# Two layers of a four-layer convolution-block kernel in one program region, the second's front issued within the first's last entry

## The chip, the cores and the metric

The kernel runs on one core of one Trainium2 chip. The metric is the time of one execution of the whole program on the device, in microseconds (us), lower is better; the number given is the median of several runs. A profile is one execution taken by the hardware profiler, and all times in its views are counted from the start of its span.

## The reference

The input is a batch of 8 images, 256 channels of 32 x 32 pixels, float32. Four layers follow each other, each with the shape of the input. In short, with x as 256 channels by 1024 pixels of one image:

```
layer 0:  n = groupnorm(groupnorm(x) + pos_emb);  gate = sigmoid(small 3-layer conv of the first norm)
          8 attention heads of width 32 on n, 2 heads of width 128 with gated queries
          y = out(feed_forward(concat(heads)));   x1 = groupnorm(y) + x
layer 1:  h = groupnorm(x1);  q, k, v = wq h + bq, wk h + bk, wv h + bv
          a = softmax(q^T k / 16);  x2 = wp (v a^T) + bp + x1
layer 2:  covariance pooling, Newton-Schulz square root, channel gates, batch norm, relu, residual
layer 3:  attention with 32-wide queries and keys, gamma * out + x3
```

What matters here is that layer 1 of image n needs only layer 0's result of image n: its first image can be worked on while layer 0 is busy with the last one.

## The kernel before, in words

`program` calls `layer0`, `layer1`, `layer2` and `layer3` one after the other. Each opens memory of its own and a `nc.Block()`, a program region with one instruction list for each engine: SyncE (SP, which issues most transfers), GpSimd (POOL), ScalarE (ACT), TensorE (PE) and VectorE (DVE). The lists run freely against each other and are ordered by semaphores alone, written out by hand: `Signal.at(n, k)` is the count that a semaphore has after step k of entry n, and `Slots` hands out PSUM tiles to named jobs in a fixed order (`wait_free` before TensorE fills a tile, `wait_full` before another engine reads it, `wait_drained` where all readers must be done). A region ends when all its lists have ended, and SP's list ends with a wait for the last store (`sp.wait_ge(stored.sem, 16 * (B + 1))`). Only then does the next region begin. The layers pass their result through a tensor in device memory (`between`).

In layers 0 and 1 an entry is one image. Seven entries run in a hardware loop (`Fori(0, B - 1)`), with parts of the next image's front issued between the instructions of the present one (`follows` is True); the eighth, `entry(B - 1, False)`, stands behind the loop and has nothing to issue ahead.

An entry of layer 0 (lines 206 to 1244) goes through the maxima of the first four small heads (`group_max`), then sixteen steps of scores, exponentials and products for the eight small heads (`steps`), then sixteen steps for the two big heads (`big_steps`: `big_scores`, `big_pv`; each is six passes at L972, two at L973 and four at L981). During the big heads VectorE divides the heads' outputs by their sums (`normalize`: reciprocal L1176, multiplication L1179), and GpSimd adds up the exponentials (`add`, L574). Behind them comes the tail: the sums of the last head (`big_den`, L826), the hidden layer (`hidden`, L996, first three quarters of the input, then the last), tanh (L790), the output products (L1066), their evacuation (L795), and the closing norm: moments (L159), the average over groups by TensorE (`stat(n, 2, "stat_post")`, L835), the power and the small steps on GpSimd (`scaling`, L548 to L551), scale and shift on ScalarE (`affine`, L694), the residual addition on GpSimd (L630) and the store (SP, L503). With a following entry, TensorE's list has that entry's projections q0, k0, q1 and values between the parts of this tail. Early in an entry SP moves the rows of maxima (`row`, L427) to where the scores read them.

Layer 1 (lines 1247 to 1689) begins with what comes once: SP loads the first image, the weights, the vectors and the constants (L1345, L1358 to L1360); GpSimd fills constant tiles; TensorE multiplies the output weights into the values' weights (`fused`, L1582, L1585); ScalarE and VectorE split all weights into a rounded high part and a rest (L1462, L1464, L1674, L1676), since products are taken as three passes of high and low parts (`split_product`, L1483). Then comes the front of image 0: moments, average (`stat`, L1477), power (`rstd`, L1372), scale and shift to h and its two parts (`normed`, L1420, L1609, L1613), and four projections `project` (q0, q1, k0, k1) with their evacuation (L1427, L1428, L1432) and rests (L1377 on GpSimd for queries, L1618 on VectorE for keys). An entry of layer 1 then makes the values (`values(n, 0)`), the maxima (L1514), scores, exponentials (L1450) and products. Its list on ScalarE, cut:

```
act.wait_ge(w_in.sem, 48)
...
act.activation(whi[:, 0:2], wraw[:, 0:2], ACT.Copy)
act.wait_ge(fused.sem, 1)
act.activation(whi[:, 2], po[0]...)
normed(0)
project(0)
with act.Fori(0, B - 1) as n:
    entry(n, True)
entry(B - 1, False)
```

## Time and profile before

| | |
|---|---|
| median of 3 runs | 3772.16 us (3768.08 to 3776.65) |
| the profiled execution, its own time | 3772.01 us |
| span of the profile, first to last instruction | 3770.3 us |
| mean granted TensorE clock, share of full | 0.952 |
| TensorE busy | 3319.9 us, 88% |
| VectorE busy | 2396.6 us, 64% |
| GpSimd busy | 1534.1 us, 41% |
| ScalarE busy | 1402.9 us, 37% |

The busy shares are averages over four layers with different limits; what a change at one place is worth is read at that place. The first transfers of layers 1, 2 and 3 are issued at 2245.86, 2943.75 and 3199.48 us. In a timeline row stand the start, the time until the last of the merged instructions ends, engine, line, operation, output and inputs by the program's names, shapes, count and, in brackets, how long the engine had been idle and what ended that. PEld is TensorE's weight load. A matrix product of 512 columns in float32 stands as two passes.

### The profile page before, as it was taken

The page shows a single profiled execution, that of the slowest core. Times are in us where ns is not written, and L with a number is a line of the kernel's source. Part 1 is how long each engine was busy: PE and PEld are TensorE (multiplying, and loading weights), DVE is VectorE, ACT ScalarE, POOL GpSimd, SP SyncE. Part 2 cuts the span into 40 slices and gives each one's busy share as a digit, 9 for nine tenths or more (in the row PEclk, how much of TensorE's full clock was granted, in tenths as well). Part 3 has the DMA queues.
Part 4 walks back from the last instruction along what each step waited for, and adds up shares of the span by engine and source line. Part 5 has one row for each costly group of instructions (what it writes and reads, how often), then busy time and mean ns, then how long its engine had stood idle before and what let it go on. Part 6 is the DMA issues. An engine that isn't in the chain of part 4 may idle for free. (4 is left out here: it accounts for less than half of the span.)

```text
span 3770.3 us, 40647 instructions
## 1 busy us (share of the span) xinstructions
PE 3319.9 (88%) x13808; PEld 1989.7 (53%) x13808; DVE 2396.6 (64%) x2086; ACT 1402.9 (37%) x1487; POOL 1534.1 (41%) x805
## 2 busy tenths in 40 slices
PE   4999999999999999998999968999999695677876
PEld 2444454454454454454454437777777585455554
DVE  2766666666666666666567636777777515366766
ACT  1452542542643633534534522222222222244343
POOL 1563462562662743644544622433333102133434
PEclk8999999999999999999999989999999898798988
DMA  3433423423514604514414410000000202000000
GB/s 92 111 98 88 107 76 101 112 56 101 134 33 108 150 10 124 140 29 118 122 49 101 107 46 12 22 33 33 22 22 11 106 1 105 25 23 34 26 29 34
DMA packets 70808, 259.46 MB, mean 69 GB/s; under 512 B 12384, under 2 KB 16480, under 8 KB 63200
## 3 DMA queue, kind: packets, MB, share of 16 engines
q1 hardware_dynamic: 54624, 173.23, 14.7%
q0 software_dynamic: 16000, 83.89, 10.7%
q8 instruction: 101, 1.65, 0.2%
q14 instruction: 83, 0.68, 0.1%
HBM read 48.15 MB, written 33.55 MB: 22 GB/s over the span
## 5 line engine op out<-in xcount | busy, mean ns | idle before, releaser
L1156 DVE TENSOR_REDUCE l_mcol<-l_slot 128x1 f32<-128x1024 f32 x640 | 769.1, 1222 | 397.6 <-PE l_slot L826 394.6
L685 ACT ACTIVATE l_probs<-l_slot 128x1024 f32<-128x1024 f32 x640 | 631.1, 1023 | 553.0 <-PE l_slot L826 313.9
L826 PE MATMUL l_slot<-l_stack 96*128 96x512 f32 (+2 forms) x2304 | 743.9, 445 | 75.3 <-ACT l_probs L685 31.5
L574 POOL TENSOR_TENSOR l_sums<-l_sums,l_probs 128x1024 f32<-128x1024 f32 x256 | 661.6, 2584 | 114.7 <-ACT l_probs L685 103.4
L826 PEld LDWEIGHTS l_slot<-l_stack 96*128 96x128 f32 (+2 forms) x2304 | 401.1, 193 | 489.3 <-ACT l_probs L685 174.3
L938 PE MATMUL l_out<-l_probs,l_v 128*32 128x512 f32 x2048 | 270.9, 604 | 0.0
L972 PE MATMUL l_slot<-l_stack 128*128 128x512 f32 x768 | 254.7, 440 | 0.0
L981 PE MATMUL l_out<-l_probs,l_v 128*128 128x512 f32 x512 | 241.6, 594 | 1.4 <-ACT l_probs L685 1.4
L2276 POOL TENSOR_TENSOR l_sum<-l_sum,l_probs 128x1024 f32<-128x1024 f32 x48 | 120.4, 2508 | 212.9 <-ACT l_probs_hi L2335 212.9
L574 POOL TENSOR_TENSOR l_sums<-l_probs 128x1024 f32<-128x1024 f32 x48 | 114.5, 2386 | 224.7 <-ACT l_probs L685 196.0
L1388 POOL TENSOR_TENSOR l_acc<-l_acc,l_probs 128x1024 f32<-128x1024 f32 x48 | 135.4, 2821 | 149.5 <-ACT l_probs L1450 149.5
L972 PEld LDWEIGHTS l_slot<-l_stack 128*128 128x128 f32 x768 | 140.5, 188 | 84.4 <-issue 60.0
L548 POOL TENSOR_TENSOR l_small<-l_small,l_minus_half 128x2 f32<-128x2 f32 x24 | 17.0, 710 | 380.5 <-DVE l_small L197 380.5
L1633 DVE TENSOR_TENSOR l_probs_lo<-l_probs,l_probs_hi 128x1024 fp32r<-128x1024 f32 x64 | 163.5, 2555 | 2.2
L1450 ACT ACTIVATE l_probs<-l_slot 128x1024 f32<-128x1024 f32 x64 | 65.7, 1027 | 266.5 <-PE l_slot L1527 231.7
L2503 DVE TENSOR_TENSOR l_probs_lo<-l_probs,l_probs_hi 128x1024 fp32r<-128x1024 f32 x64 | 110.2, 1723 | 74.2 <-ACT l_probs_hi L2335 74.1
L593 POOL TENSOR_TENSOR l_qm_km<-l_qm_km,l_combined 128x1024 fp32r<-128x1024 f32 x32 | 75.5, 2359 | 165.4 <-ACT l_combined L733 165.4
L981 PEld LDWEIGHTS l_out<-l_probs,l_v 128*128 128x128 f32 x512 | 95.3, 188 | 78.8 <-issue 64.1
L883 PE MATMUL l_slot<-l_w,l_sh 128*128 128x512 f32 x256 | 120.2, 602 | 16.9 <-DVEq L1151 14.4
L1483 PE MATMUL l_out<-l_probs_hi,l_v_hi 128*128 128x512 f32 x256 | 104.7, 409 | 27.1 <-DVE l_probs_lo L1633 27.1
L2378 PE MATMUL l_out<-l_probs_hi,l_v_hi 128*128 128x512 f32 x256 | 111.7, 436 | 16.9 <-DVE l_probs_lo L2503 12.0
L587 POOL DMA_DIRECT2D l_sums<-l_probs x96 | 84.8, 883 | 89.5 <-DMA l_sums<-l_probs 57.7
(283 smaller groups left out, 6053.0 us busy)
## 6 DMA issues: line engine op xcount, KB each, us to landing
l_stack<-l_probs SPq DMA_DIRECT2D x384, 128.0 KB, 2.8
l_sums<-l_probs POOLq DMA_DIRECT2D x48, 1024.0 KB, 7.0
l_x<-x SPq DMA_DIRECT2D x32, 1024.0 KB, 4.9
l_sums<-l_probs POOLq DMA_DIRECT2D x48, 512.0 KB, 5.0
l_stack<-l_combined SPq DMA_DIRECT2D x16, 1024.0 KB, 6.8
l_stack<-l_qm_km SPq DMA_DIRECT2D x16, 1024.0 KB, 4.8
l_sums<-l_probs SPq DMA_DIRECT2D x8, 1024.0 KB, 4.6
l_combined<-x SPq DMA_DIRECT2D x8, 1024.0 KB, 6.0
```

The source lines that it names most:

```text
L574: pool.tensor_tensor(dst, dst if t > 1 else pr[:, tile_at[hd, 0] % RING], pr[:, tile_at[hd, t] % RING], ALU.add)\
L685: act.activation(pr[:, e % RING], slots.tile(f"s_{hd}_{t}")[:], ACT.Exp, scale=scale).then_inc(exped.sem, 1)
L826: mm = pe.matmul(out, l, r[:, h * HALF:(h + 1) * HALF], start=i == 0, stop=i == len(left) - 1)
L883: mm = pe.matmul(slots.tile(job)[:, i * 2 * C:(i + 1) * 2 * C], sh[:, c, t * P:(t + 1) * P], wv[:, c], start=c == 0, stop=c == CK - 1)
L938: mm = pe.matmul(po[j * HD:(j + 1) * HD, h * HALF:(h + 1) * HALF], v[:, t, at:at + HD], pr[:, tile_at[heads[g][j], t] % RING, h * HALF:(h ...
L972: pe.matmul(out, keys[i][:, t * P:(t + 1) * P], queries[l][:, cols], start=k == 0, stop=False)
L981: mm = pe.matmul(out, v[:, t, C + b * P:C + (b + 1) * P], p_, start=t == 0, stop=t == NT - 1)
L1156: dve.tensor_reduce(mcol[:, i, t:t + 1], slots.tile(job)[:], AX.X, ALU.max).then_inc(slots.free_sem(job), 1)
L1388: pool.tensor_tensor(acc[:], pr[:, 0] if t == 1 else acc[:], pr[:, t % RING], ALU.add).then_inc(added.sem, 1)
L1633: dve.tensor_tensor(plo[:, t % SPLITS], pr[:, t % RING], phi[:, t % SPLITS].bitcast(F32), ALU.subtract).then_inc(split.sem, 1)
L2276: pool.tensor_tensor(acc[:], pr[:, 0] if t == 1 else acc[:], pr[:, t % RING], ALU.add).then_inc(added.sem, 1)
L2378: mm = pe.matmul(out, left[c][l], right[c][r], start=first and i == 0, stop=last and i == len(passes) - 1)
```

## The change

All layers now take their memory from one arena at fixed addresses (`Common`, `Memory`), with PSUM and the constants (`cst`, `ones`, `first_row`, `minus_half`, `shift`) set up once and shared, and each layer function returns its five lists as functions (`Layer`) in place of opening a region. Layers 0 and 1 share one region: each engine runs the first's list, then the second's. Layer 1's one-time work and the front of its image 0 are cut into parts (`begin_sync`, `begin_gpsimd`, `begin_scalar`, `begin_tensor`, `begin_vector`), which layer 0 issues inside `entry(B - 1, False)`:

- SP: image 0, weights and vectors, behind the stack fill and ahead of the rows of maxima. The memory is that of layer 0's own input, position and projection weights, which the last entry no longer reads.
- TensorE: the fused weights behind big step 3 and the average behind big step 8; q0 ahead of the hidden layer, q1 between its two parts, k0 ahead of the output products, k1 behind the closing average. Layer 1's tiles for these are layer 0's third slot and its output tile.
- ScalarE: weight parts behind the exponentials of big steps 3 and 6, h behind that of 13; evacuation of q0 ahead of tanh, q1 behind it, k0 behind the outputs' evacuation, k1 behind the closing norm.
- VectorE: moments ahead of the first `normalize`, weight rests and the norm's small steps behind the second, h and its rest behind the third; k0's rest ahead of the closing moments, k1's behind them.
- GpSimd: the power behind the second big head's addition 2, the queries' rests ahead of `scaling(2, n)`.

Layer 0's store is now waited for by layer 1: by SP ahead of its entries, and by ScalarE ahead of the first exponential. Layers 2 and 3 keep regions of their own and load no constants. The diff, without changes of indentation and cut to its core:

```diff
+    begin_after = {3: "fused", 8: "stat"}
+    begin_after_exp = {3: "w_hi", 6: "fused", 13: "h"}
...
+            else:
+                slots.wait_full(sp, n, "c2")
+                sp.wait_ge(stored.sem, stored.at(0, 16))
+                begin(sp)
                 for hd in heads[0][:-1]:
...
-            sp.wait_ge(stored.sem, 16 * (B + 1))
...
                     if t:
                         add(n, bigs[b], t, acc[:, b])
+                if not follows and (b, t) == (1, 2):
+                    begin(pool, "rstd")
...
+            else:
+                begin(pool, "query_rests")
                 scaling(2, n)
...
+                elif i in begin_after_exp:
+                    begin(act, begin_after_exp[i])
...
+            else:
+                begin(act, "q0")
...
+            else:
+                begin(act, "q1")
                 for c in range(CK):
                     slots.wait_full(act, n, f"o{c}")
                     act.activation(fin[:, c], slots.tile(f"o{c}")[:], ACT.Identity, bias=hvec[:, 5 + c:6 + c]).then_inc(slots.free_sem(f"o{c}"), 1)
...
+            else:
+                begin(act, "k0")
                 act.wait_ge(gn[2][1].sem, gn[2][1].at(n, 4))
                 for c in range(CK):
                     affine(2, n, fin, fin, c, acts)
+            if not follows:
+                begin(act, "k1")
...
+                if not follows and i in begin_after:
+                    if i == min(begin_after):
+                        slots.wait_drained(pe, n, "den_g1")
+                    begin(pe, begin_after[i])
                 big_den(n, 1)
...
+            else:
+                begin(pe, "q0")
                 pe.wait_ge(vecs.sem, vecs.done(n, "norm_2"))
                 hidden(n, range(2 * CK - 1))
...
+            else:
+
+                pe.wait_ge(acts.sem, acts.done(n, f"po{G + BIG - 1}"))
+                begin(pe, "q1")
                 pe.wait_ge(vecs.sem, vecs.done(n, "norm_3"))
                 hidden(n, [2 * CK - 1])
...
+            else:
+                begin(pe, "k0")
...
+            else:
+                begin(pe, "k1")
+                for job in ("o0", "o1", "stat_post"):
+                    slots.wait_drained(pe, n, job)
...
+            else:
+                begin(dve, "moments")
                 normalize(n, 0, "den_g0")
...
                 normalize(n, 1, "den_g1")
+            if not follows:
+                begin(dve, "w_lo")
+                begin(dve, "affine")
                 normalize(n, 2, "den_big0")
+            if not follows:
+                begin(dve, "h")
...
+            else:
+                begin(dve, "k0")
                 slots.wait_drained(dve, n, "o0")
                 slots.wait_drained(dve, n, "o1")
...
                 group_moments(dve, n, fin, stats, small[2], gn[2][0])
                 group_variance(dve, n, small[2], gn[2][0], slots, "stat_post", EPS)
+            if not follows:
+                begin(dve, "k1")
...
+    slots = Slots(sems, nc, "l1", common.psum[2:4], slot_jobs,
...
+    po = common.psum[:CK]
...
+    def begin_sync(sp):
+        load(sp, 0)
+        sp.dma_start(wraw[:], w1.rearrange("p (a c m) -> p a c m", a=4, c=CK)).then_inc(w_in.sem, 16)
+        sp.dma_start(vec[:], v1.rearrange("p (a c) -> p a c", c=CK)).then_inc(w_in.sem, 16)
+        sp.sem_inc(stored.sem, 16)
...
+        sp.wait_ge(before.sem, before.at(B - 1, 16))
...
+    def begin_gpsimd(pool, part):
+        if part == "rstd":
+            pool.sem_inc(added.sem, RING)
+            pool.sem_inc(res_ready.sem, CK)
+            rstd(pool, 0)
+        else:
+            query_rests(pool, 0)
...
+    def begin_scalar(act, part):
+        if part == "w_hi":
+            act.wait_ge(w_in.sem, 32)
+            act.activation(whi[:, 0:2], wraw[:, 0:2], ACT.Copy).then_inc(w_hi_set.sem, 1)
+        elif part == "fused":
+            act.wait_ge(fused.sem, 1)
+            act.activation(whi[:, 2], slots.tiles[0][:, 0:CK * C].rearrange("p (c m) -> p c m", c=CK), ACT.Copy).then_inc(w_hi_set.sem, 1)
+        elif part == "h":
+            leading_h(act, 0)
+        else:
+            leading_qk(act, 0, part)
...
+            act.wait_ge(before.sem, before.at(B - 1, 16))
                 for t in range(NT):
...
+    def begin_tensor(pe, part):
+        if part == "fused":
+            pe.wait_ge(w_in.sem, 32)
+            product, moved_bias = slots.tiles[0][:, 0:CK * C], slots.tiles[0][:, CK * C:CK * C + CK]
+            for c in range(CK):
+                for m in range(CK):
+                    pe.matmul(product[:, c * C:(c + 1) * C], wraw[:, 2, m, c * P:(c + 1) * P], wraw[:, 3, m], start=m == 0, stop=m == CK - 1)
+            for c in range(CK):
+                for m in range(CK):
+                    mm = pe.matmul(moved_bias[:, c:c + 1], wraw[:, 3, m, c * P:(c + 1) * P], bv[:, m:m + 1], start=m == 0, stop=m == CK - 1)
+            mm.then_inc(fused.sem, 1)
+        elif part == "stat":
+            pe.wait_ge(w_set.sem, 3)
+            slots.open(pe)
+            pe.sem_inc(exped.sem, NT)
+            pe.sem_inc(pv_done.sem, SPLITS)
+            stat(pe, 0)
+        else:
+            project(pe, 0, part)
...
+    def begin_vector(dve, part):
+        if part == "moments":
+            moments(dve, 0)
+        elif part == "w_lo":
+
+            dve.wait_ge(w_hi_set.sem, 1)
+            dve.tensor_tensor(wlo[:, 0:2], wraw[:, 0:2], whi[:, 0:2].bitcast(F32), ALU.subtract).then_inc(w_set.sem, 1)
+            dve.wait_ge(w_hi_set.sem, 2)
+            dve.tensor_tensor(wlo[:, 2], slots.tiles[0][:, 0:CK * C].rearrange("p (c m) -> p c m", c=CK), whi[:, 2].bitcast(F32),
+                              ALU.subtract).then_inc(w_set.sem, 1)
+
+            dve.tensor_tensor(out_bias[:], slots.tiles[0][:, CK * C:CK * C + CK], bp, ALU.add).then_inc(w_set.sem, 1)
+        elif part == "affine":
+            dve.wait_ge(w_set.sem, 3)
+            dve.sem_inc(split.sem, RING)
+            dve.sem_inc(po_read.sem, CK)
+            affine(dve, 0)
+        elif part == "h":
+            normed(dve, 0)
+        else:
+            key_rest(dve, 0, int(part[1]))
+
...
-    layer0(nc, sems, x, between[0], w0, w0_last, v0, pos_emb, const)
-    layer1(nc, sems, between[0], between[1], w1, v1, const)
-    layer2(nc, sems, between[1], between[2], w2, v2, const)
-    layer3(nc, sems, between[2], out, w3, v3, const)
+    common = Common(nc, sems)
+    first = layer0(nc, sems, common, x, between[0], w0, w0_last, v0, pos_emb, const)
+    second = layer1(nc, sems, common, first.stored, between[0], between[1], w1, v1)
+    third = layer2(nc, sems, common, between[1], between[2], w2, v2)
+    fourth = layer3(nc, sems, common, between[2], out, w3, v3)
+
+    with nc.Block() as block:
+        @block.sync
+        def _(sp):
+            first.sync(sp, second.begin_sync)
...
+    for layer in (third, fourth):
+        with nc.Block() as block:
+            block.sync(layer.sync)
```

## Rows read from the trace of the kernel before

**Rows 1.** Two stretches of the stages view: us, busy us of each engine, granted clock.
```profile
2136.00:2203.00 67.00, 66.90 (x250) 38.93 (x251) 25.84 (x7) 21.80 (x23) 33.38 (x14) 1.00 0.04 8
...
2246.00:2267.00 21.00, 4.83 (x18) 4.03 (x18) 9.60 (x21) 4.03 (x4) 2.11 (x6) 0.58 0.30 107
```

**Rows 2.** Timeline of the join: start us, us, instruction, count, idle before and releaser.
```profile
2232.28 0.59 PE L835 MATMUL l_slot<-l_small,l_cst 128*128 128x4 f32 x2 [4.60 <-DVE l_small L168]
...
2233.73 0.71 POOL L548 TENSOR_TENSOR l_small<-l_small,l_minus_half 128x2 f32<-128x2 f32 x1 [32.83 <-DVE l_small L197]
...
2235.30 2.37 ACT L694 ACTIVATE l_qm_km<-l_qm_km,l_small 128x1024 f32<-128x1024 f32 x2 [6.47 <-POOL l_small L551]
...
2241.38 0.40 SPq L503 DMA_DIRECT2D x<-l_qm_km  x1
...
2245.86 0.39 SPq L1345 DMA_DIRECT2D l_x<-x  x1
...
2254.17 3.69 PE L1582 MATMUL l_out<-l_w_raw 128*128 128x256 f32 x8 [21.30 <-DMA l_cst<-const]
...
2263.43 1.54 DVE L1609 TENSOR_SCALAR l_h<-l_x,l_small 128x1024 f32<-128x1024 f32 x2
...
2267.35 0.50 PEld L1483 LDWEIGHTS l_slot<-l_h_hi,l_w_hi 128*128 128x128 f32 x2 [6.27 <-issue]
...
2271.79 0.42 PEld L1483 LDWEIGHTS l_slot<-l_h_hi,l_w_hi 128*128 128x128 f32 x2
...
2277.39 0.42 PEld L1483 LDWEIGHTS l_slot<-l_h_hi,l_w_hi 128*128 128x128 f32 x2
...
2280.19 0.41 PEld L1483 LDWEIGHTS l_out<-l_w_hi,l_h_hi 128*128 128x128 f32 x2
...
2283.29 2.06 PE L1514 MATMUL l_slot<-l_k_hi,l_q_hi 128*128 128x512 f32 x8
```

**Rows 3.** Timeline of the first layer's last entry, from its big heads on.
```profile
2179.02 2.34 POOL L574 TENSOR_TENSOR l_sums<-l_sums,l_probs 128x1024 f32<-128x1024 f32 x1 [1.18 <-ACT l_probs L685]
...
2182.41 6.55 DVE L1176 RECIPROCAL l_combined<-l_combined 128x1024 f32<-128x1024 f32 x1 [24.99 <-ACT l_combined L650]
...
2186.76 1.02 ACT L685 ACTIVATE l_probs<-l_slot 128x1024 f32<-128x1024 f32 x1 [2.54 <-PE l_slot L973]
...
2189.00 2.33 DVE L1179 TENSOR_TENSOR l_combined<-l_combined 128x1024 f32<-128x1024 f32 x1
...
2200.96 1.98 PE L826 MATMUL l_slot<-l_sums,l_ones 128*128 128x512 f32 x4
...
2218.85 8.83 PE L1066 MATMUL l_slot<-l_msh_h,l_w_f 128*128 128x512 f32 x16 [2.17 <-DVE l_msh_h L1221]
```

**Rows 4.** Timeline elsewhere: prices of the same or similar instructions.
```profile
1880.54 0.28 PE L835 MATMUL l_slot<-l_small,l_cst 128*128 128x4 f32 x2
...
1961.58 7.03 PE L1066 MATMUL l_slot<-l_msh_h,l_w_f 128*128 128x512 f32 x16
...
2257.69 0.95 PE L1585 MATMUL l_out<-l_vec,l_w_raw 128*128 128x1 f32 x8
...
2277.82 1.12 ACT L1432 ACTIVATE l_k_hi<-l_slot,l_vec 128x1024 fp32r<-128x1024 f32 x1 [0.68 <-PE l_slot L1483]
...
2278.97 1.28 DVE L1618 SCALAR_TENSOR_TENSOR l_k_lo<-l_slot,l_vec,l_k_hi 128x1024 fp32r<-128x1024 f32 x1 [11.74 <-ACT l_k_hi L1432]
...
2964.54 1.89 PE L1911 MATMUL l_chain<-l_xt 128*128 128x256 f32 x8
```

**Rows 5.** Timeline: first exponential of the second layer; maxima rows of the first's last entry.
```profile
2300.58 1.02 ACT L1450 ACTIVATE l_probs<-l_slot 128x1024 f32<-128x1024 f32 x1
...
2001.36 23.26 SPq L427 DMA_DIRECT2D l_stack<-l_neg_max_tiles  x3
...
2025.79 3.97 PE L826 MATMUL l_slot<-l_stack 97*128 97x512 f32 x8 [0.49 <-DVE l_mcol L1156]
```

**Rows 6.** Groups by line, ScalarE, whole span: count, busy us, mean ns, idle before.
```profile
L806 ACT ACT_TABLE_LOAD x1 | 1.3, 1283 | 19.1 <-PE l_slot L1084 19.1
```

More of the change, by code:

```diff
@@ L1 @@
-from contextlib import ExitStack
+from dataclasses import dataclass
+import math
 import concourse.bass as bass
@@ new lines, in layer0, with sig @@
+    sb = Memory(nc, common.base, "l0_", 2368)
+    def sig(name, per, granted=0):
+        return Signal(sems, nc, "l0_" + name, per, granted)
+    vec = sb("vec", [P, v0.shape[1]])
+    hvec = sb("half_vec", [P, 8])
+    mcol = sb("mcol", [P, G * HG + BIG, NT])
+    neg_tiles = sb("neg_max_tiles", [NT, ROW_RING, P], F32R)
+    stats = sb("stats", [P, CK, NHALF, 6])
+    small = [sb(f"small{i}", [P, 12, CK]) for i in range(3)]
+    wf2 = sb("w_f2", [P, CK, C])
+    v = sb("v", [P, NT, 2 * C])
+    acc = sb("sums", [P, HG, N])
@@ new lines, in scalar @@
+        act.wait_ge(w_in.sem, 80)
+        act.wait_ge(fused.sem, 1)
+        act.activation(wf2[:], slots.tiles[0][:, 0:CK * C].rearrange("p (c m) -> p c m", c=CK), ACT.Copy).then_inc(wf2_set.sem, 1)
+        act.wait_ge(halved.sem, 3)
+        first_norm(0)
+        for layer in (1, 2, 3):
+            gate_net(0, layer)
+        for job in ("q0", "k0", "q1"):
+            hi(0, job)
+        extra(0, "v0")
+        extra(0, "v1")
+        with act.Fori(0, B - 1) as n:
+            entry(n, True)
@@ new lines, in stat, with split_product @@
+    def stat(pe, n):
+        slots.wait_free(pe, n, "stat")
+        pe.wait_ge(gn_step.sem, gn_step.at(n, 5))
+        pe.matmul(slots.tile("stat")[:, 0:2 * CK], gmean, small[:, GN_MEAN:GN_SQUARE + 1], start=True, stop=True).then_inc(slots.full_sem("stat"), 1)
+    def split_product(pe, out, left, right, first, last):
+        passes = [(l, r, c) for l, r in ((0, 0), (1, 0), (0, 1)) for c in range(len(left))]
+        for i, (l, r, c) in enumerate(passes):
+            mm = pe.matmul(out, left[c][l], right[c][r], start=first and i == 0, stop=last and i == len(passes) - 1)
+        return mm
@@ L2143, in layer3, with row @@
-def layer3(nc, sems, x_in, x_out, w3, v3, const):
+                product(u, f"z{i}", T, Z)
+        def row(u, k, column, matrix, step):
+            job = f"row{k}"
+            slots[u].wait_free(pe, job)
+            pe.wait_ge(vecs[u].sem, vecs[u].done(0, step))
+            for c in range(CK):
+                mm = pe.matmul(slots[u].bank[:, 0:C], cols[:, u, column, c:c + 1].broadcast_to([P, P]), mats[:, u, matrix, c],
+                               start=c == 0, stop=c == CK - 1)
+            mm.then_inc(slots[u].full_sem, 1)
@@ new lines, in second_layers @@
+        def second_layers(h):
+            own = slots[h * HALF_B]
+            own.wait_free(pe, "second")
+            for a in range(2):
+                for c in range(CK):
+                    mm = pe.matmul(own.bank[:, (a * CK + c) * HALF_B:(a * CK + c + 1) * HALF_B], w2t[:, a, c * P:(c + 1) * P],
+                                   hidden[0:R, h, a], start=True, stop=True)
+            mm.then_inc(own.full_sem, 1)
+        for u in range(B):
+            pe.wait_ge(acts[u].sem, acts[u].done(0, f"z{ITERS - 2}"))
+            product(u, "t2", Z, Y)
```

3491 lines of the change are left out of this document (1700 added, 1791 removed).

## The prediction

> **What bounds the kernel now.** The page's chain of waits reaches back only to the start of the fourth layer (each region's end stops it), so for this change I read the stages of the span around the place where the first layer ends and the second begins, then the timeline there, then the timeline of the first layer's last entry. The stages show the two kinds of time [rows 1]: in the 67 us in which the last entry's big heads run, TensorE is busy for 66.9 us at full clock and is the bound; in the 21 us after the region change it is busy for 4.8 us, at a granted clock of 0.58. The timeline says what the empty time is [rows 2]. The average that closes the first layer's last norm is multiplied at 2232.28. Behind it come the power on GpSimd, two normalisations on ScalarE, two additions on GpSimd and the store, issued at 2241.38. The next region's first transfer is issued at 2245.86, 4.5 us later. TensorE waits until 2254.17 for the last of four loads, fuses the second layer's output weights into its values, waits for the norm, and begins the projections at 2267.35. The second layer's own work, its maxima, begins at 2283.29. So from the closing norm to the first maximum 2283.3 - 2232.3 = 51.0 us go by, and nothing of it but the norm, the additions and the store belongs to the first layer.
>
> The profiled execution took 3772.01 us by its own clock (span 3770.3 us, 1.7 us outside it); the median of the three runs is 3772.16 us, so the sum below, made against 3772.0, is also one against the median. About 0.2%, 7.5 us, is what a measurement of this kernel can tell from no change.
>
> **The change part by part.** It removes one region change and takes the second layer's first loads, weight split, norm and four projections (q0, q1, k0, k1) out of the 51 us into the first layer's last entry, between instructions that are already there. What is left behind the closing norm, and what the moved work costs where it now stands, is the whole sum.
>
> *What is left.* Behind the closing average (0.59 us) TensorE has k1 and the first half of the values. TensorE stood idle before, so I price k1 as the first projection was after the last idle time: 2271.79 - 2267.35 = 4.4 us; the values took 2283.29 - 2280.19 = 3.1 us [rows 2]. Together 8.1 us. In parallel, ScalarE's normalisations end at 2235.30 + 2.37, 5.4 us behind the average; then k1's evacuation, 1.12, and VectorE's rest of it, 1.28 [rows 2, 4]: 7.9 us. Both end at 8.1 us, so 51.0 - 8.1 = 42.9 us go. If TensorE stays at the lower of its two clocks through both, k1 takes twice its 2.8 us at full clock (2280.19 - 2277.39) and the values 6.2: 12.4 us. That is the far end.
>
> *Fused weights and the average inside the big heads.* TensorE is saturated there, so they cost what they take. The product is 8 passes of 256 columns: 1.89 us at full clock by the third layer's like row; the bias product took 0.95 at the lower clock and at most that at the higher, I take 0.7 [rows 4]. With the 0.28 us average: 2.9 us. The ends are 2.6 (half of the 3.69 + 0.95 measured at the lower clock, plus the average) and 4.9 us (all of it).
>
> *q0 and q1* stand among the hidden layer's products, where TensorE is never out of work: 2.8 us each, 5.6 us.
>
> *k0* stands in front of the output products. There TensorE waited 2.17 us for VectorE [rows 3]; k0 fills that, and 2.8 - 2.2 = 0.6 us stay. The ends are 0 and 2.8 us.
>
> *The output products* took 8.83 us behind that wait, and 7.03 in the entry before, where a projection filled the same place [rows 3, 4]. With no idle time ahead of them they should run at the higher clock throughout: -1.8 us, at worst 0.
>
> *k0's evacuation and rest* stand on ScalarE behind the last output's evacuation and on VectorE ahead of the closing moments. They are on the path: 1.12 + 1.28 = 2.4 us.
>
> The closing average thus comes 2.9 + 5.6 + 0.6 - 1.8 + 2.4 = 9.7 us later, and **the sum is 9.7 - 42.9 = -33.2 us: 3738.8, rounded 3739 us.** With every cost at its kind end, 2.6 + 5.6 + 0 - 1.8 + 2.4 = 8.8, the gain is 34.1 us, 3738; with every cost at the other end, 4.9 + 5.6 + 2.8 + 0 + 2.4 = 15.7, and the late clock, it is 51.0 - 12.4 - 15.7 = 22.9 us, 3749.
>
> *What I cost at nothing, and its cover.* ScalarE's three weight and norm pieces stand between exponentials, each of which waits 2.54 us for TensorE [rows 3]; the largest is the two normalisations, 2.37 us by the same shape. VectorE's moments, weight rests and norm go into its idle time: 25.0 us before the reciprocal at 2182.41 alone. The norm needs GpSimd's power, which stands behind the addition of 2179.02; with the average that gives the reciprocal a start some half a microsecond later than the shift of 2.9. From there 6.55 + 2.33, and the rescaled input and its rests as they took before (2267.35 - 2263.43 = 3.9): ready at about 2182.4 + 2.9 + 0.5 + 12.8 = 2198.6. TensorE comes to q0 after the sums of 2200.96, at 2205.8, so 7 us lie between. If that cover went, every microsecond would be TensorE's. GpSimd's query rests have 32.8 us of idle time before 2233.73.
>
> On SP's queue two large loads and a small one now stand ahead of the last entry's rows of maxima, first issued at 2001.36; the same loads took 2254.17 - 2245.86 = 8.3 us to land, so the row lands by about 2011. Scores use it from 2025.79 [rows 5]; 14 us of cover. Dropped constant loads and memsets in the later layers, and the changed addresses, I take as 0.
>
> *The added wait.* ScalarE now waits for the first layer's last store before the second layer's first exponential, and all later work on ScalarE stands behind it. The store is issued 9.1 us behind the closing average and was over within 4.5; the first exponential comes 17.3 us behind the first maximum (2300.58) [rows 2, 5], so 25 behind the average. The wait costs nothing.
>
> *A rule that speaks against it.* ScalarE's list now has Copy and Identity between Exp and Tanh in new places. The trace has one table load in the whole span, 1.28 us at the very start [rows 6], with these functions already mixed, so I take none. The Trainium skill, ScalarE: Activation LUTs, section What ACT_TABLE_LOAD costs, puts every switch to a different set at about 2.66 us with its drain. If the seven new pieces each switched, the sum by that figure would be about 19 us worse, as an estimate from the page; by the row's own 1.28 it would be 9 us worse, by the trace 0.
>
> **The rivals.** *Late operand.* The norm's small steps slip behind the rest of GpSimd's additions, up to the one that ends with the sums at 2200.96. Then the chain of 12.8 us and the power end near 2217.5, and q0 waits some 12 us: 3751. Against it: the power is written in behind the third addition of five more.
>
> *Maxima behind the store.* If the values or maxima, not only the exponentials, come after the store, they start at 9.1 + 4.5 + 3.1 = 16.7 us behind the average instead of 8.1: 3747.5. The code puts the wait behind both.
>
> *No effect.* The region changes that stay, or a wait I overlook, hold the second layer as before: 3772. Against it: the 8.3 us of loads and the 4.5 us of the region change have no reader left.
>
> *Slower.* Merging the programs makes the table loads return in the loops, at the first Exp and the first Tanh of each entry on ScalarE. At 1.28 us [rows 6] it takes 33.2 / 1.28 = 26 of them on the path to eat the gain; two in each of the 24 entries of the first, second and fourth layers would be 61 us, 3800. For it: the compiler places these loads, and the program's outline is new. Against it: the loops and the functions are the same, and there is one load now.
>
> **How the numbers follow.** The forecast, with its own range of 3736 to 3749, has 0.75; the late operand 0.08; the maxima behind the store 0.08; no effect 0.05; slower 0.04. The range takes in the worst sum and the two milder rivals, and some 4 us that the runs scatter about their median: 3731 to 3751. Faster by over 0.2% are the first three, 0.91; the same 0.05; slower 0.04.
>
> **What would show it.** In the new profile there should be some 8 us between the closing average and the first maximum, TensorE working through the big heads with the fused product among them, no wait before q0, the output products near 7.0 us, the closing moments 2.4 us behind the output's evacuation, and the first exponential not released by the store. A wait of TensorE for the norm's rests before q0, values slower than 3.1 us, or a second table load would prove a step wrong.

## The result and the profile after

| | before | changed |
|---|---|---|
| median, first measurement | 3774.36 us, 4 runs | 3737.59 us, 4 runs (3735.97 to 3741.09) |
| median, second measurement | 3773.71 us, 9 runs | 3737.54 us, 5 runs (3730.12 to 3742.50) |
| profiled execution, span | 3770.3 us | 3739.4 us |

The ratio is 0.9906 with a 95% interval of 0.9889 to 0.9924, and 0.9906 (0.9890 to 0.9921) the second time: between 29 and 42 us faster. The forecast was 3739.

Whole executions scatter by some 10 us, so the join itself is compared inside each profile, from the store of the entry before the last one to the second layer's first maximum. In two profiles of before that took 2283.29 - 1984.12 = 299.2 and 300.2 us, in two of the changed kernel 2249.70 - 1982.84 = 266.9 and 265.6: 33.4 us less. From the first maximum to the end of the span nothing can be told apart: 1487.0 and 1494.6 us before, 1489.7 and 1492.3 after.

The rows below are read in the order of the prediction. First the timeline of the changed kernel in the last entry's big heads, which answers to the prices of [rows 4] and the exponentials of [rows 3].

```profile
2156.46 1.89 PE L1581 MATMUL psum<-l_w_raw 128*128 128x256 f32 x8
...
2158.19 0.95 PE L1584 MATMUL psum<-l_vec,l_w_raw 128*128 128x1 f32 x8
...
2161.12 1.02 ACT L739 ACTIVATE l_probs<-psum 128x1024 f32<-128x1024 f32 x1 [5.15 <-PE psum L1036]
```

The fused product takes 1.89 us and the bias product 0.95; the next exponential waits 5.15 us for TensorE where those of [rows 3] wait 2.54. The two cost 2.6 us together, and the average's product is another 0.28.

The timeline of the same kernel, from the norm's rest to k0:

```profile
2196.11 4.54 DVE L1693 TENSOR_TENSOR l_h_lo<-l_h,l_h_hi 128x1024 fp32r<-128x1024 f32 x2
...
2199.82 3.04 POOL L625 TENSOR_TENSOR l_sums<-l_sums,l_probs 128x1024 f32<-128x1024 f32 x1 [0.25 <-ACT l_probs L739]
...
2202.91 1.98 PE L889 MATMUL psum<-l_sums,common_ones 128*128 128x512 f32 x4 [0.80 <-POOL l_sums L625]
...
2204.33 1.03 PE L1561 MATMUL psum<-l_h_hi,l_w_hi 128*128 128x512 f32 x2
...
2207.52 10.46 PE L1059 MATMUL psum<-l_combined,l_w 128*128 128x512 f32 x24
...
2220.60 3.59 PE L1059 MATMUL psum<-l_combined,l_w 128*128 128x512 f32 x8
```

The rests of h are ready at 2196.11 + 4.54 = 2200.65. q0 begins at 2204.33 with no wait, while the sums' product ahead of it still runs (until 2204.89). So the operand is there, 3.7 us early. But the sums' product itself waits 0.80 us for GpSimd's last addition. While VectorE rescales the input and takes its rests, three additions take 2.92, 3.30 and 3.04 us; in before's profile the same three take 2.35 to 2.39, and the sums' product follows there without a wait.

The timeline of the join, which answers to [rows 2]; the last row is the second layer's first exponential [rows 5]:

```profile
2227.44 2.34 POOL L1456 TENSOR_TENSOR l_q_lo<-l_q,l_q_hi 128x1024 fp32r<-128x1024 f32 x1 [15.17 <-ACT l_q L1502]
...
2227.66 3.19 DVE L1306 SCALAR_TENSOR_TENSOR l_msh_h<-l_qm_km,l_msh_h 128x1024 f32<-128x1024 f32 x1
...
2230.91 3.70 PE L1141 MATMUL psum<-l_msh_h,l_w_f 128*128 128x512 f32 x8 [0.51 <-DVE l_msh_h L1306]
...
2234.65 1.12 ACT L855 ACTIVATE l_qm_km<-psum,l_half_vec 128x1024 f32<-128x1024 f32 x1 [0.60 <-PE psum L1141]
...
2236.81 1.28 DVE L1698 SCALAR_TENSOR_TENSOR l_k_lo<-psum,l_vec,l_k_hi 128x1024 fp32r<-128x1024 f32 x1 [5.95 <-ACT l_k_hi L1504]
...
2238.01 2.46 DVE L215 BATCH_NORM_STATS2 l_stats<-l_qm_km 128x6 f32<-128x512 f32 x4
...
2241.34 0.59 PE L898 MATMUL psum<-l_small,common_cst 128*128 128x4 f32 x2 [6.73 <-DVE l_small L224]
...
2241.80 1.20 PE L1561 MATMUL psum<-l_h_hi,l_w_hi 128*128 128x512 f32 x2
...
2246.74 0.39 PE L1561 MATMUL psum<-l_w_hi,l_h_hi 128*128 128x256 f32 x2
...
2249.70 2.06 PE L1611 MATMUL psum<-l_k_hi,l_q_hi 128*128 128x512 f32 x8
...
2250.55 0.40 SPq L556 DMA_DIRECT2D x<-l_qm_km  x1
...
2266.97 1.02 ACT L1537 ACTIVATE l_probs<-psum 128x1024 f32<-128x1024 f32 x1
```

The output products wait 0.51 us in their middle, for VectorE. VectorE's product there, L1306, takes 3.19 us, while GpSimd works on a query rest; the other fifteen instructions of this line in the span take 1.22 to 1.23. From the last output's evacuation, over at 2235.77, k0's evacuation and rest hold the closing moments until 2238.01. Behind the closing average (2241.34) come k1 (4.9 us) and the values (3.0), and the first maximum is 8.36 us behind it where it was 51.0. The store is issued 0.85 us after that maximum; the first exponential begins at 2266.97 with nothing in brackets, long after the store's landing (its median is 4.5 us from issue).

The stages view of those 8.36 us (busy us of TensorE, its weight load, VectorE, ScalarE and GpSimd, then the granted clock):

```profile
2241.34:2249.70 8.36, 8.36 (x39) 7.16 (x39) 1.77 (x4) 3.50 (x3) 5.23 (x6) 0.70 0.00 0
```

TensorE has no idle time left there, at a granted clock of 0.70. And the groups by line of ScalarE, whole span, which answer to [rows 6]:

```profile
L870 ACT ACT_TABLE_LOAD x1 | 1.3, 1283 | 18.4 <-PE psum L1163 18.4
```

One table load, as before.

### The profile page after: what moved, and what is told of

Same layout as the page of the kernel before. It is cut to its first block and busy times, and to the rows that moved or that the text cites. A ratio compares the mean times of both kernels' runs of the same rounds, so it can differ in the third digit from the quotient of the medians.

```text
span 3739.4 us, 40628 instructions
## 1 busy us (share of the span) xinstructions
PE 3314.9 (89%) x13808; PEld 1992.9 (53%) x13808; DVE 2402.2 (64%) x2086; ACT 1403.4 (38%) x1487; POOL 1526.8 (41%) x798
## 5 line engine op out<-in xcount | busy, mean ns | idle before, releaser
L1234 DVE TENSOR_REDUCE l_mcol<-psum 128x1 f32<-128x1024 f32 x640 | 769.8, 1222 | 398.2 <-PE psum L889 395.2
L739 ACT ACTIVATE l_probs<-psum 128x1024 f32<-128x1024 f32 x640 | 631.2, 1024 | 554.0 <-PE psum L889 317.0
L889 PE MATMUL psum<-l_stack 96*128 96x512 f32 (+2 forms) x2304 | 744.1, 445 | 75.8 <-ACT l_probs L739 33.2
L889 PEld LDWEIGHTS psum<-l_stack 96*128 96x128 f32 (+2 forms) x2304 | 400.2, 192 | 490.6 <-ACT l_probs L739 181.3
L1001 PE MATMUL psum<-l_probs,l_v 128*32 128x512 f32 x2048 | 270.9, 604 | 0.0
L1035 PE MATMUL psum<-l_stack 128*128 128x512 f32 x768 | 252.9, 437 | 0.0
L1044 PE MATMUL psum<-l_probs,l_v 128*128 128x512 f32 x512 | 241.9, 595 | 1.4 <-ACT l_probs L739 1.4
L1035 PEld LDWEIGHTS psum<-l_stack 128*128 128x128 f32 x768 | 140.3, 188 | 82.9 <-issue 59.5
L1537 ACT ACTIVATE l_probs<-psum 128x1024 f32<-128x1024 f32 x64 | 65.8, 1028 | 262.8 <-PE psum L1624 262.8
L946 PE MATMUL psum<-l_w,l_sh 128*128 128x512 f32 x256 | 120.2, 602 | 17.0 <-DVEq L1229 14.4
L1561 PE MATMUL psum<-l_probs_hi,l_v_hi 128*128 128x512 f32 x256 | 106.0, 414 | 28.6 <-DVE l_probs_lo L1736 28.6
L2443 PE MATMUL psum<-l_probs_hi,l_v_hi 128*128 128x512 f32 x256 | 111.7, 436 | 18.0 <-DVE l_probs_lo L2567 12.6
```

Of the source, the lines that this page charges most:

```text
L739: act.activation(pr[:, e % RING], slots.tile(f"s_{hd}_{t}")[:], ACT.Exp, scale=scale).then_inc(exped.sem, 1)
L889: mm = pe.matmul(out, l, r[:, h * HALF:(h + 1) * HALF], start=i == 0, stop=i == len(left) - 1)
L946: mm = pe.matmul(slots.tile(job)[:, i * 2 * C:(i + 1) * 2 * C], sh[:, c, t * P:(t + 1) * P], wv[:, c], start=c == 0, stop=c == CK - 1)
L1001: mm = pe.matmul(po[j * HD:(j + 1) * HD, h * HALF:(h + 1) * HALF], v[:, t, at:at + HD], pr[:, tile_at[heads[g][j], t] % RING, h * HALF:(h ...
L1035: pe.matmul(out, keys[i][:, t * P:(t + 1) * P], queries[l][:, cols], start=k == 0, stop=False)
L1044: mm = pe.matmul(out, v[:, t, C + b * P:C + (b + 1) * P], p_, start=t == 0, stop=t == NT - 1)
```

## The experiments

All edits are made on the changed kernel. The table holds, in us, the time of each and three stretches of its profile: from the seventh store to the closing average, from there to the first maximum, and their sum. Kernels of one group ran beside each other, with their own runs of the kernel before; medians of different groups are compared by the ratio.

| kernel | median | ratio to before, 95% interval | to the average | to the maximum | sum |
|---|---|---|---|---|---|
| before, two profiles | 3771.26 | 0.9993 (0.9983 to 1.0003) | 248.2, 247.6 | 51.0, 52.6 | 299.2, 300.2 |
| changed, two profiles | 3737.54 | 0.9906 (0.9890 to 0.9921) | 258.5, 257.6 | 8.4, 8.1 | 266.9, 265.6 |
| all parts behind the entry | 3767.46 | 0.9993 (0.9982 to 1.0003) | 244.8 | 49.4 | 294.2 |
| projections behind | 3737.03 | 0.9913 (0.9896 to 0.9929) | 249.0 | 15.9 | 265.0 |
| k0's evacuation first | 3734.49 | 0.9905 (0.9889 to 0.9921) | 255.7 | 7.8 | 263.5 |
| k1 first | 3733.27 | 0.9906 (0.9892 to 0.9921) | 257.6 | 6.1 | 263.7 |
| k0's evacuation and k1 first | 3728.49 | 0.9885 (0.9870 to 0.9900) | 254.8 | 4.0 | 258.8 |
| fused product twice | 3740.10 | 0.9919 (0.9905 to 0.9933) | 260.3 | 8.3 | 268.6 |
| values behind the store | 3744.68 | 0.9928 (0.9913 to 0.9943) | 257.8 | 18.8 | 276.7 |
| wait filled | 3727.98 | 0.9881 (0.9864 to 0.9897) | 258.8 | 8.5 | 267.4 |
| both first, wait filled | 3724.28 | 0.9870 (0.9852 to 0.9889) | 255.6 | 6.3 | 261.9 |

### All parts behind the entry

Is it the region or the place? On every engine the begin parts are collected and issued behind the whole of the first layer's list.

```diff
-            first.tensor(pe, second.begin_tensor)
+            parts = []
+            first.tensor(pe, lambda pe, part: parts.append(part))
+            for part in parts:
+                second.begin_tensor(pe, part)
```

> One program region, the new memory layout and the new loops are kept, but the second layer's loads, weight split, norm and all four projections stand behind the whole of the first layer's last entry on each engine, as before the change. My theory, that the gain is work covered by the last entry: the closing average comes where it came before, and only the 4.5 us between the store's issue and the first load, and up to 1 us for the constant that is not loaded again, fall away: 3767 to 3770 us, with 45 to 47 us from the closing average to the first maximum. Rival, that the region change itself held the second layer: about 3738 us as in the changed kernel. Side question, whether the second layer's steady entries take 82.5 us as in the changed kernel's profile (then layout or program outline makes them slower) or 81.8 as before.

Timeline of this kernel at the join:

```profile
2222.05 0.59 PE L898 MATMUL psum<-l_small,common_cst 128*128 128x4 f32 x2 [4.60 <-DVE l_small L224]
...
2231.14 0.40 SPq L556 DMA_DIRECT2D x<-l_qm_km  x1
...
2231.58 0.47 SPq L1423 DMA_DIRECT2D l_x<-x  x1
...
2242.11 3.75 PE L1581 MATMUL psum<-l_w_raw 128*128 128x256 f32 x8 [19.46 <-DMA l_vec<-v]
...
2271.45 2.08 PE L1611 MATMUL psum<-l_k_hi,l_q_hi 128*128 128x512 f32 x8
```

The first load is issued right behind the store, 0.44 us against 4.5 before. But TensorE still waits 19.5 us for the loads, and the norm follows as it did: 49.4 us instead of 51.0. The median is 3767.46, and the ratio 0.9993 doesn't differ from no change. One region alone gives next to nothing, at most some 7 us by the interval; the rival falls. Of the 4.0 us won between the store and the first load little arrives, where 45 to 47 us had been expected in place of the 49.4: TensorE is released 10.5 us behind the first load's issue, not 8.3, as the load of the weights now takes 9.0 us to land where it took 6.9. The loads now stand right behind the store; that this is what slows them is not shown. The way to the closing average is 3 us shorter than before's, of which the output products are 1.7 (below); the rest is not explained.

### Projections behind

Loads, weights and norm stay early, the four projections with evacuations and rests go behind the closing average, on TensorE for instance:

```diff
-            else:
-                begin(pe, "q0")
...
-                begin(pe, "k1")
+                for job in ("q0", "q1", "k0", "k1"):
+                    begin(pe, job)
```

> Loads, weight split, fused product, average and norm stay in the last entry; the four projections with their evacuations and rests stand behind the closing average. My theory, that a projection among the first layer's products costs what it takes and is worth little there: the closing average comes 2.9 us later than before the change instead of 9.1, so 6.2 us earlier than in the changed kernel, and from it to the first maximum 0.6 + 15.9 = 16.5 us go by instead of 8.4 (15.9 is what the four took before the change): 2 us above the changed kernel, about 3739.5 us. If TensorE stays at the lower clock throughout, 4 x 4.9 + 3.0 = 22.6 us behind the average, about 3746. Rival, that the place of the projections is most of the gain: 3737.6 + 15.9 = 3753 us.

Timeline of this kernel, TensorE and VectorE:

```profile
2216.94 7.13 PE L1131 MATMUL psum<-l_msh_h,l_w_f 128*128 128x512 f32 x16 [2.19 <-DVE l_msh_h L1297]
...
2218.22 1.23 DVE L1297 SCALAR_TENSOR_TENSOR l_msh_h<-l_qm_km,l_msh_h 128x1024 f32<-128x1024 f32 x1
...
2228.66 0.39 PE L893 MATMUL psum<-l_small,common_cst 128*128 128x4 f32 x2 [4.59 <-DVE l_small L224]
...
2244.59 2.08 PE L1601 MATMUL psum<-l_k_hi,l_q_hi 128*128 128x512 f32 x8
```

The average comes 9 us earlier than in the changed kernel, where 6.2 had been expected, and the first maximum 15.9 us behind it: the sum is 265.0 against 266.9 and 265.6, and the median the same within the scatter. Whether q0, q1 and k0 run among the first layer's products or behind them makes no difference that these profiles show, as TensorE has to run them in either place. So of the 33 us, nearly all, 294.2 - 265.0 = 29 us, comes from the loads, the weight split and the norm. The other 5, by which all parts behind the entry is ahead of before, are not all the region's: 1.7 of them are the faster output products, and 1 to 2 more lie ahead of these, unexplained.

The first row has a second finding. The output products run in 7.13 us behind a wait of 2.19 us; in [rows 3] they took 8.83 behind the same wait, and in the second profile of before 8.79. All parts behind the entry has 7.13 behind 2.17 us too. The second row is the VectorE product for which the changed kernel's output products wait: with the query rests behind the tail it takes 1.23 us, and TensorE has no wait in the middle.

### k0's evacuation first, k1 first, and both

Two moves inside the join, alone and together:

```diff
             else:
                 begin(act, "q1")
+                begin(act, "k0")
...
-            else:
-                begin(act, "k0")
```

```diff
+            if not follows:
+                begin(pe, "k1")
             stat(n, 2, "stat_post")
...
+            if not follows:
+                begin(act, "k1")
             act.wait_ge(gn[2][1].sem, gn[2][1].at(n, 4))
```

> Only the evacuation of k0 on ScalarE moves, ahead of the two outputs' evacuations, into ScalarE's idle time. My theory, that k0's evacuation and VectorE's rest of it lie on the path ahead of the closing moments: the moments begin 2.4 us earlier and everything behind them too: about 3735.2 us, -2.4 against the changed kernel. Rival, that the closing moments or the first maximum wait for something else: no change, 3737.6.

> Only k1 moves: its matmuls ahead of the closing average, into TensorE's 6.7 us of idle time, and its evacuation ahead of ScalarE's two closing normalisations. My theory, that what is left behind the closing average is k1 and the first values in a row: the first maximum comes 4.4 to 4.9 us earlier behind the average, 3.5 us behind it instead of 8.4: about 3733 us. Rival, that k1 at the lower clock ends late enough to delay the average, or that the closing normalisations and the store then set the time: less than 1 us gained.

> k0's evacuation and k1 both moved as in the two runs before. My theory, that the two lie one behind the other on the path: their gains add, the closing moments 2.4 us earlier and the first maximum some 2.3 to 4.5 us earlier behind the average: 3731 to 3733 us. Rival, that k1 now ends behind the earlier average and only shares the gain: as k1 alone, 3733.3, or slower.

Timeline with k0's evacuation first:

```profile
2230.31 1.11 ACT L856 ACTIVATE l_qm_km<-psum,l_half_vec 128x1024 f32<-128x1024 f32 x1 [0.60 <-PE psum L1140]
...
2231.52 2.47 DVE L215 BATCH_NORM_STATS2 l_stats<-l_qm_km 128x6 f32<-128x512 f32 x4 [3.81 <-issue]
...
2234.86 0.38 PE L897 MATMUL psum<-l_small,common_cst 128*128 128x4 f32 x2 [4.59 <-DVE l_small L224]
```

The closing moments begin 0.1 us behind the last output's evacuation (2230.31 + 1.11) instead of 2.2 us, and the sum is 2 to 3 us less than in the changed kernel's two profiles. That the evacuation was on the path is shown by the trace; the ratio alone, 0.9905, wouldn't show it.

Timeline with k1 first:

```profile
2234.39 0.59 PE L898 MATMUL psum<-l_small,common_cst 128*128 128x4 f32 x2 [3.94 <-DVE l_small L224]
...
2235.66 0.79 PE L1562 MATMUL psum<-l_w_hi,l_h_hi 128*128 128x256 f32 x2 [0.68 <-DVEq L251]
...
2236.24 0.63 PE L1562 MATMUL psum<-l_w_hi,l_h_lo 128*128 128x256 f32 x2
...
2240.50 1.77 PE L1612 MATMUL psum<-l_k_hi,l_q_hi 128*128 128x512 f32 x7
```

k1 has gone, and the values begin 1.3 us behind the average, released when VectorE has read the average out of PSUM. But most of them run at the lower clock, 4.84 us instead of 3.0, and the first maximum is 6.1 us behind the average: 2 us won, where 4.4 to 4.9 were expected. Timeline with both:

```profile
2233.30 0.39 PE L897 MATMUL psum<-l_small,common_cst 128*128 128x4 f32 x2 [1.81 <-DVE l_small L224]
...
2234.70 0.40 PE L1561 MATMUL psum<-l_w_hi,l_h_lo 128*128 128x256 f32 x2
...
2237.31 2.02 PE L1611 MATMUL psum<-l_k_hi,l_q_hi 128*128 128x512 f32 x8
```

Here TensorE waited only 1.81 us ahead of the average, where it waited 3.94 with k1 alone. The values run at the upper clock, and 4.0 us separate the average and the first maximum. The two add up to 7 to 8 us in the sum, and 9 in the median, beside the changed kernel on one chip (3728.49 against 3737.54), where 3731 to 3733 had been expected. That the clock stayed up here is not a lasting gain: behind the same 1.81 us it was down in the last experiment below.

### Fused product twice

The price of an early piece in the big heads, doubled (the second copy overwrites the first):

```diff
-            for c in range(CK):
+            for c in [*range(CK), *range(CK)]:
                 for m in range(CK):
                     pe.matmul(product[:, c * C:(c + 1) * C], ...
```

> The product of the output weights and that of the bias run twice inside the big heads; nothing else changes. My theory, that TensorE is the bound there and the product costs what it takes: the closing average, and the end, come 2.6 us later: 3740 us. Rival, that it lies in idle time or delays a due exponential by more: 0, or over 5 us later.

Timeline of this kernel:

```profile
2153.02 3.62 PE L1581 MATMUL psum<-l_w_raw 128*128 128x256 f32 x16
...
2160.30 1.02 ACT L739 ACTIVATE l_probs<-psum 128x1024 f32<-128x1024 f32 x1 [7.77 <-PE psum L1036]
```

The next exponential waits 7.77 us: 2.62 more for the second copy, as 5.15 was 2.61 more than 2.54 for the first. The median is 2.6 us higher, as expected, but the two intervals overlap; the row is what shows the price. In this stretch TensorE is the bound and each piece costs itself.

### Values behind the store

The prediction's rival, made on purpose: TensorE waits for the first layer's store ahead of the values.

```diff
         def entry(n, follows):
+            pe.wait_ge(before.sem, before.at(B - 1, 16))
             values(n, 0)
```

> TensorE, too, waits for the first layer's last store, ahead of the second layer's first values; ScalarE's wait stays where it is. It is the prediction's rival of the maxima behind the store, made on purpose. If the place of the wait decides, as I hold, the values begin when the store has landed, 4.5 us behind its issue, 8 us later than now: 3745 to 3746 us. If a wait there is covered by something else, 3737.5.

Timeline of this kernel:

```profile
2246.79 0.40 SPq L556 DMA_DIRECT2D x<-l_qm_km  x1
...
2251.22 0.79 PE L1561 MATMUL psum<-l_w_hi,l_h_hi 128*128 128x256 f32 x2 [7.93 <-DMA x<-l_qm_km]
...
2256.49 1.98 PE L1611 MATMUL psum<-l_k_hi,l_q_hi 128*128 128x512 f32 x8
```

TensorE is released 4.4 us behind the store's issue, after 7.93 us of idle time, and the values then run at the lower clock (5.3 us instead of 3.0): 18.8 us from the average to the maximum, 10 more than in the changed kernel's profiles, and 3744.68 us, by the two ratios some 8 more. The wait costs nothing only because it stands behind the values and the maxima.

### Is the second layer slower? And: wait filled

In the changed kernel's profile the six periods between the second layer's stores sum to 494.7 us, in before's to 490.7. I took this for a loss caused by the new outline. Stages view, TensorE's busy us and granted clock, of two of these periods of the changed kernel:

```profile
2334.69:2418.78 84.09, 79.49 (x351) 0.96 0.07 25
2584.26:2665.49 81.23, 76.62 (x351) 1.00 0.07 26
```

Both periods do the same work; in the first, and in three others of the six, the clock is down for a while. The timeline says where (two entries, at the same place):

```profile
2560.73 0.80 PE L1561 MATMUL psum<-l_probs_hi,l_v_hi 128*128 128x512 f32 x1 [2.65 <-DVE l_probs_lo L1736]
...
2561.32 0.63 PE L1561 MATMUL psum<-l_probs_hi,l_v_lo 128*128 128x512 f32 x1
...
2643.36 0.50 PE L1561 MATMUL psum<-l_probs_hi,l_v_hi 128*128 128x512 f32 x1 [2.65 <-DVE l_probs_lo L1736]
```

TensorE waits 2.65 us for the last split of the probabilities. In one entry the products behind it run in 0.63 to 0.80 us each, which is the lower of the two levels, in the other in 0.39 to 0.50. The kernels before and changed were then profiled a second time, and ten products that nobody reads were put into that wait:

```diff
+                if follows and t == NT - 1:
+                    for _ in range(10):
+                        pe.matmul(slots.tiles[0][:, HALF:N], first_row[:], shift[:, 0:HALF], start=True, stop=True)
                 pe.wait_ge(split.sem, split.at(n, t + 1))
```

> The changed kernel as it is, for a measurement beside the others on one chip and a second profile: 3737 us. If the lower clock in the second layer's loop, seen in four or five of its steady entries in every profile of the new outline and in none of before, belongs to the outline, the six periods between its stores sum to 493 to 495 us again; if it was chance, to 490.7 as before.

> The kernel before as it is, for a second profile of its second layer. If the lower clock in the loop belongs to the new outline, the granted clock stays at its upper level there, the periods between stores are 81.8 us and six of them 490.7; if one profile of before was luck, some of them are 82.5 to 84 and the sum is 492 to 495, and the changed kernel lost nothing there.

> In the second layer's loop TensorE multiplies ten 512-column products whose result nobody reads, in the 2.65 us in which it waits for the last split of the probabilities, in the seven entries that another follows; the rest of the changed kernel stays. My theory, that this idle time is what lets the granted clock fall in the new outline, and that the fall is the second layer's loss of 4 us: the clock stays at its upper level through the loop, every period between stores is 81.3 us, their sum 487.6 instead of 494.7, and the time 5 to 7 us shorter, 3731 us. Rival, that the clock falls for another reason: sum 493 to 495 and 3737 us, or longer if the products delay the last split's.

The same view of two periods of before's second profile:

```profile
2367.98:2449.76 81.78, 77.33 (x351) 1.00 0.07 26
2449.76:2534.36 84.60, 80.13 (x351) 0.96 0.07 25
```

Its six sum to 495.1 us, and the changed kernel's, again, to 498.0. So the fall of the clock doesn't need the new outline: it comes in before too, behind the same wait (2.60 us there), and before's first profile happened to show none of it. Whether the outline makes it more frequent stays open. Of the periods in the nine profiles of the new outline without the fill, 35 of 54 took over 82.5 us, three to five in every profile; of before's twelve, two. The sums hardly differ even so, 494.3 us in the mean of the nine and 492.9 in that of before's two, as at the upper clock an entry takes 81.8 us before and 81.3 now. And with the wait filled:

```profile
2335.47:2416.74 81.27, 78.97 (x361) 1.00 0.07 26
2579.44:2660.76 81.32, 79.03 (x361) 1.00 0.07 26
```

The clock is 1.00 in all six, the sum 488.0, and the row behind the wait shows that the products fit into it:

```profile
2557.27 0.50 PE L1561 MATMUL psum<-l_probs_hi,l_v_hi 128*128 128x512 f32 x1 [0.34 <-DVE l_probs_lo L1739]
```

In the next kernel, which has the fill too, the six sum to 488.0 again, all at a clock of 1.00. Twelve of twelve at the upper clock, where without the fill 35 of 54 were not: the idle time is what lets the clock fall. The median is 3727.98 us beside 3737.54, 9.6 us less, with intervals that just overlap; the six periods give 7 to 10 of these.

### Both first, wait filled

> k0's evacuation and k1 moved, and the idle time in the second layer's loop filled. My theory, that the three have nothing to do with each other: 3728.5 less the 7 to 9.5 us of the fill alone, 3719 to 3722 us, with six periods summing to 488. Rival, that the earlier start already gave back what the lower clock cost, or that a part of the gains was scatter: 3725 to 3728.

3724.28 us is the lowest median, 0.9870 of before. It is short of the expected 3719 to 3722, and its interval overlaps those of its two halves. The profile says where some of it went:

```profile
2235.17 0.39 PE L897 MATMUL psum<-l_small,common_cst 128*128 128x4 f32 x2 [1.81 <-DVE l_small L224]
...
2236.82 0.63 PE L1561 MATMUL psum<-l_w_hi,l_h_lo 128*128 128x256 f32 x2
...
2241.51 2.45 PE L1611 MATMUL psum<-l_k_hi,l_q_hi 128*128 128x512 f32 x8
```

The values ran at the lower clock again in this execution, so that 6.3 us lie between the average and the maximum instead of 4.0, although TensorE's wait ahead of the average was the same 1.81 us. And the loop had less to give back than in the changed kernel: with both moves and no fill its six periods summed to 492.1, so the fill gives 4.1 us there, where 7 to 9.5 had been expected; by the two ratios the time fell by some 6.

## Why the prediction held, and where it didn't

**What is left behind the average.** 8.1 us predicted, 8.4 and 8.1 measured. k1 took 4.9 us for 4.4, the values 3.0 for 3.1.

**How much later the average comes.** 9.7 us predicted; 258.5 - 248.2 = 10.3 and 257.6 - 247.6 = 9.9 measured. Its terms: the fused products and the average 2.9 for 2.9. q0 takes 3.19 us from its first row to the next, 0.56 of which the sums still cover: 2.6, priced at 2.8, and q1 2.6 likewise. k0's evacuation and rest hold the moments for 2.2, priced at 2.4. The last three were priced 0.6 too high together, which hides a part of the two misses that follow: 0.6 for the output products and 0.8 for a wait that was priced at nothing.

**The step that missed** is the output products with k0: "-1.8 us", because "with no idle time ahead of them they should run at the higher clock throughout". Behind the end of the hidden products (2220.60 + 3.59 = 2224.19) k0 and the outputs end at 2230.91 + 3.70 = 2234.61, 10.4 us; before it was 2.17 + 8.83 = 11.0. So 0.6 was gained, where 0.6 - 1.8 = -1.2 was predicted. Two things were overlooked. The query rest on GpSimd, costed at nothing for its idle time there, runs beside VectorE's L1306 and makes it 3.19 us long; TensorE waits 0.51 for that; the products themselves ran at the upper clock, as predicted. And the 8.83 is no price of the wait alone: behind waits of 2.17 and 2.19 us the same products took 7.13 in two other kernels, at a granted clock of 1.00. Behind this idle time the clock was down in two profiles and up in two.

**What was costed at nothing.** The norm's operand was ready at 2200.65, 217.8 us behind the seventh store, where the predicted 2198.6 is 214.5 behind it. With GpSimd's additions beside them VectorE's rescaled input and rests took 8.1 us, where 3.9 had been taken from before; the rests alone took 4.54, where the same two take 2.35 in the second layer's loop. 3.7 us of cover were left of 7.

GpSimd's additions became longer in turn, and this was overlooked: the chain of sums was on the path, and TensorE waited 0.8 us for it, in all ten profiles with the early norm and in none of the three without (both of before, and all parts behind the entry). The row of maxima is issued at 2001.58 behind the three loads, 18.7 us behind the seventh store instead of 17.2, and no wait for it shows. Every exponential still waits for TensorE and not the other way round, but the cover of 2.54 us was nearly used up once: the exponential behind the two normalisations waits only 0.25 us. The store's wait is covered by 12 us.

The Trainium skill's page Trainium Architecture — The Big Picture, section What this means for kernel authors, says that VectorE and GpSimd share one pair of ports under an exclusive lock; the 3.19 us instead of 1.22 agree with that, and so do the 1.23 us in projections behind, where GpSimd's instruction stands elsewhere.

**Table loads.** The rival that was slower needed 26 of them; there is one, 1.28 us. The Trainium skill, ScalarE: Activation LUTs, section Table sets: the hidden batching unit, has copy and identity in every set, and tanh in the set of exp; the trace agrees.

**The sum.** -33.2 us predicted for the join, -33.4 measured in it as the mean of two profiles each. The mechanism held, but that the two numbers are so close is in part luck: the misses above have both signs, before's second profile has 52.6 us behind the average where the sum took 51.0, and output products at the upper clock, as in two other kernels, would have made before 1.7 us shorter. One slip in the working changes nothing: 5.4 + 1.12 + 1.28 is 7.8 us, not 7.9.

## What to carry to other kernels

Where one stage ends and the next begins, look first for transfers, weights and norms that need nothing of the stage that ends: they gave 29 of the 33 us. A piece that the bound engine must run anyway costs the same on either side of the seam, unless it fills idle time that stays there (k1, and the evacuation of k0, which the first placing had put on the path). And a short idle time of TensorE inside a loop costs more than itself, when the clock is down behind it: look at the granted clock period by period, and in more than one profile.

## What the runs showed of the hardware

- Ten products without a use, put into a wait of 2.65 us that recurs in every entry, kept the granted clock at 1.00 in twelve of twelve periods and took 9.6 us off the median of the changed kernel; with both moves made, where the loop had lost less, it was some 6 by the ratios, which is inside the scatter. The Trainium skill, TensorE: Matmul & The Clock Gate, section HAM oscillation — how this bites in real kernels, describes a loop whose clock falls in every one of its waits for a transfer; here, in a wait for VectorE, it fell behind some of these waits and not behind others of the same length (four of six and five of six in the changed kernel, none and two of six before).
- The same output products behind the same wait took 7.13 or 8.83 us. What decides is open: no run here could choose it.
- A VectorE product of 1.22 us took 3.19 beside a GpSimd subtraction of 2.34 us. It goes the other way too: GpSimd additions of 2.35 to 2.39 us took 2.92 to 3.30 beside VectorE's rescaled input and rests.
